# A sandwich block on one core: centred second-layer weights, the heavy bias by matmul, another last stage, one table set for Ln and Exp

## The diff under test

ScalarE is given the table set that holds both logarithm and exponential, at the start and after each group of Gelus. The loads that the build puts in by itself remain for functions that the current set lacks. Between routing groups the logarithm is replaced: VectorE takes the exponent bits of the sum for the new base and keeps the mantissa as the first factor of the next group; one logarithm is left, after the last group. The second-layer weights and biases are centred once, early, so that their outputs have no mean over the features. The heavy bias becomes a fifth accumulating matmul per tile. In the last stage VectorE does all routed sums; squares with an accumulated sum run on ScalarE (even rows) and VectorE (odd rows); VectorE does the norm's scale and the residual sum in one instruction per tile. GpSimd has no work there.

```diff
+                nc.scalar.preload_act_table_set(LOG_EXP)
                 input_roots(act, 0)
...
+                link(nc.vector.memset(w2l[0:LIGHT, 1, :], 0.0))
+                for w, mean in ((w2h, w2h_mean), (w2l, w2l_mean)):
+                    link(nc.vector.tensor_reduce(mean[:, :], w[:, :, :], AX.X, ALU.add))
+                    link(nc.vector.tensor_scalar(mean[:, :], mean[:, :], 1.0 / D, None, ALU.mult))
+                    nc.vector.tensor_tensor(w[:, :, :], w[:, :, :],
+                                            mean[:, :, None].to_broadcast(list(w.shape)), ALU.subtract)
...
-                for b in range(B):
-                    pool.wait_ge(s_ffc, 2 * (b + 1))
-                    nc.gpsimd.tensor_tensor(heavy[:, row, :], heavy[:, row, :],
-                                            b2[:, :, :].to_broadcast([P, QB, D]), ALU.add).then_inc(s_bias, 1)
-                pool.wait_ge(s_wcol, 1)
-                for k, b in enumerate(ROUTED_BY_POOL):
...
-                for b in range(0, B, 2):
-                    pool.wait_ge(s_on[0], b // 2 + 1)
-                    nc.gpsimd.tensor_tensor(heavy[:, row, :], heavy[:, row, :], x[:, row, :],
-                                            ALU.add).then_inc(s_fin[0], 1)
...
+                def squares(b):
+                    act.wait_ge(s_y, b + 1)
+                    for i in range(b * QB, (b + 1) * QB):
+                        ins = nc.scalar.activation(light[:, i, :], heavy[:, i, :], ACT.Square, accum_out=ss[:, i:i + 1])
+                    ins.then_inc(s_sqr, 1)
...
-                    act.wait_ge(s_r, 3 + 2 * r)
-                    n = GROUP_STEPS[r]
-                    nc.scalar.activation(ts[:, :], tt[:, n:n + 1], ACT.Ln, ...)
+                    nc.scalar.preload_act_table_set(LOG_EXP)
...
                     for t in range(QB):
+                        nc.tensor.matmul(psum[:, BANK_HEAVY, t * P:(t + 1) * P],
+                                         hid[0:LIGHT + 1, b % 2, 0, t * P:(t + 1) * P],
+                                         w2l[:, 1, :], start=True, stop=False)
...
+                def rebase(total):
+                    link(nc.vector.tensor_scalar(expo[:, :], total.bitcast(I32), 23, None, ALU.logical_shift_right))
+                    link(nc.vector.scalar_tensor_tensor(out=beta[:, :], in0=expo[:, :], scalar=LN2, in1=beta[:, :],
+                                                        op0=ALU.mult, op1=ALU.add))
+                def mantissa(total):
+                    link(nc.vector.tensor_scalar(tt[:, 0:1].bitcast(I32), total.bitcast(I32), MANTISSA, UNIT,
+                                                 ALU.bitwise_and, ALU.bitwise_or))
...
+                    rebase(total)
                     nc.vector.tensor_scalar(z[:, :], u[:, :], beta[:, 0:1], CLIP, ALU.subtract, ALU.min)\
                       .then_inc(s_r, 1)
-                    link(nc.vector.memset(tt[:, 0:1], 1.0))
+                    mantissa(total)
...
+                for h in range(2):
+                    for b in half(h):
+                        routed_sum(b)
+                    for b in half(h)[1::2]:
+                        ins = squares(b)
                     link(ins)
+                    dve.wait_ge(s_sqr, HALF_ROWS // 2 * (h + 1))
+                    nc.vector.tensor_scalar(vg[:, 0, tiles(h)], ss[:, tiles(h)], 1.0 / D, LN_EPS, ALU.mult, ALU.add)\
+                      .then_inc(s_ln[2], 1)
...
+                    for b in half(h):
+                        for i in range(b * QB, (b + 1) * QB):
+                            ins = nc.vector.scalar_tensor_tensor(out=heavy[:, i, :], in0=heavy[:, i, :],
+                                                                 scalar=vr[:, 0, i:i + 1], in1=x[:, i, :],
+                                                                 op0=ALU.mult, op1=ALU.add)
+                        ins.then_inc(s_fin, 1)
```

More of the change, by code:

```diff
@@ L8 @@
 U32 = mybir.dt.uint32
+I32 = mybir.dt.int32
 ALU = mybir.AluOpType
@@ L33 @@
 K_ROUTE = 8.0
+T_SHIFT = 16
 REBASE = 13
-T_SHIFT = 16
+K_BITS = 3
+EXP_BIAS = 127
+MANTISSA = 0x007FFFFF
+UNIT = 0x3F800000
 CLIP = 60.0
@@ L45 @@
 LN2 = 0.6931471805599453
-LOG_K = 2.0794415416798357
 LOG_SHIFT = 32
+LOG_EXP = "natural_log_exp_and_others"
 class Chain:
@@ L99, in program @@
         w2h = sb("w2h", [P, HC, D])
-        w2l = sb("w2l", [LIGHT + 1, D])
-        b2 = sb("b2", [P, 1, D])
+        w2l = sb("w2l", [LIGHT + 1, 2, D])
+        w2h_mean = sb("w2h_mean", [P, HC])
+        w2l_mean = sb("w2l_mean", [LIGHT + 1, 2])
         x = sb("x", [P, TILES, D])
@@ L191, in program @@
                   (b1c[0:LIGHT, 0:1], col(b1_l)), (b1c[:, 1:], b1_h.rearrange("(c p) -> p c", p=P)),
-                  (w2h[:, :, :], w2_h.rearrange("(c p) d -> p c d", p=P)), (w2l[0:LIGHT, :], w2_l),
-                  (w2l[LIGHT:LIGHT + 1, :], row(b2_l)),
-                  (b2[:, 0, :], row(b2_h).to_broadcast([P, D]))]
+                  (w2h[:, :, :], w2_h.rearrange("(c p) d -> p c d", p=P)), (w2l[0:LIGHT, 0, :], w2_l),
+                  (w2l[LIGHT:LIGHT + 1, 0, :], row(b2_l)), (w2l[LIGHT:LIGHT + 1, 1, :], row(b2_h))]
         with nc.Block() as block:
@@ L989, in program @@
         s_ffc = sem("s_ffc")
-        s_bias = sem("s_bias")
         s_hones = sem("s_hones")
@@ L996, in program @@
         s_wcol = sem("s_wcol")
[L997 to L1001, removed]
+        s_y = sem("s_y")
+        s_sqr = sem("s_sqr")
+        s_fin = sem("s_fin")
         s_out = sem("s_out")
@@ L1016, in program @@
             vt = tmp("vt", [P, 2, TILES])
-            nm = tmp("nm", [P, TILES])
+            ss = tmp("ss", [P, TILES])
             xr = tmp("xr", [P, TILES, D])
@@ L1034, in program @@
             beta = tmp("beta", [B, 1])
+            expo = tmp("expo", [B, 1], I32)
             ts = tmp("ts", [B, 1])
@@ L1060, in _ @@
                     nc.gpsimd.tensor_tensor(x[:, row, :], x[:, row, :], ao[:, row, :], ALU.add).then_inc(s_x2, 1)
-                for b in range(B):
-                    pool.wait_ge(s_ffc, 2 * (b + 1))
-                    row = slice(b * QB, (b + 1) * QB)
-                    nc.gpsimd.tensor_tensor(heavy[:, row, :], heavy[:, row, :],
-                                            b2[:, :, :].to_broadcast([P, QB, D]), ALU.add).then_inc(s_bias, 1)
-                pool.wait_ge(s_wcol, 1)
-                for k, b in enumerate(ROUTED_BY_POOL):
[L1068 to L1074, removed]
-                for b in range(0, B, 2):
-                    pool.wait_ge(s_on[0], b // 2 + 1)
-                    row = slice(b * QB, (b + 1) * QB)
-                    nc.gpsimd.tensor_tensor(heavy[:, row, :], heavy[:, row, :], x[:, row, :],
-                                            ALU.add).then_inc(s_fin[0], 1)
             @block.scalar
@@ L1170, in _ @@
                 nc.scalar.activation(e[:, :], z[:, :], ACT.Exp, accum_out=zsum[:, :]).then_inc(s_ra, 1)
-                act.wait_ge(s_ra, 1)
-                nc.scalar.activation(ts[:, :], zsum[:, :], ACT.Ln).then_inc(s_ra, 1)
                 done = 2
                 for r in range(REBASES):
-                    act.wait_ge(s_r, 2 + 2 * r)
+                    act.wait_ge(s_r, 2 + r)
                     nc.scalar.activation(f[:, :], z[:, :], ACT.Exp).then_inc(s_ra, 1)
@@ L1179, in _ @@
                     done += GELUS_BESIDE[r]
-                    act.wait_ge(s_r, 3 + 2 * r)
-                    n = GROUP_STEPS[r]
-                    nc.scalar.activation(ts[:, :], tt[:, n:n + 1], ACT.Ln,
-                                         scale=float(K_ROUTE ** -n * 2.0 ** -T_SHIFT)).then_inc(s_ra, 1)
-                act.wait_ge(s_r, 2 + 2 * REBASES)
+                    nc.scalar.preload_act_table_set(LOG_EXP)
+                act.wait_ge(s_r, 2 + REBASES)
+                nc.scalar.activation(ts[:, :], tt[:, GROUP_STEPS[-1]:GROUP_STEPS[-1] + 1], ACT.Ln,
+                                     scale=float(K_ROUTE ** -GROUP_STEPS[-1] * 2.0 ** -T_SHIFT)).then_inc(s_ra, 1)
+                act.wait_ge(s_r, 3 + REBASES)
                 nc.scalar.activation(e[:, :], z[:, :], ACT.Exp).then_inc(s_ra, 1)
@@ L1189, in _ @@
                 ff_copy(B - 1)
+                nc.scalar.preload_act_table_set(LOG_EXP)
                 for h in range(2):
+                    for b in half(h)[::2]:
+                        squares(b)
                     layer_norm(2, h)
-                for h in range(2):
-                    normed(h)
             @block.tensor
@@ L1243, in second_layer @@
                                                hid[0:LIGHT + 1, b % 2, 0, t * P:(t + 1) * P],
-                                               w2l[:, :], start=True, stop=True)
+                                               w2l[:, 0, :], start=True, stop=True)
                     ins.then_inc(s_ff, 1)
@@ L1252, in second_layer @@
                                                    hid[:, b % 2, 1 + c, t * P:(t + 1) * P], w2h[:, c, :],
```

(47 more changed lines are left out.)

## What the kernel has to compute

```
x = x + layernorm(differential_attention(layernorm(x)))        # 16 heads, causal
x = x + layernorm(ffn(layernorm(x)))

def ffn(x):                                  # light branch on every token, heavy branch on 128 of 512
    light = gelu(rms_norm(x, g_l) @ w1_l + b1_l) @ w2_l + b2_l       # 64 hidden
    s = x . routing_token
    b = -relu(s)
    for 50 steps:                            # EPS = 0.1, K_ROUTE = 8
        a = EPS * log(8) - EPS * logsumexp((s + b) / EPS)
        b = -relu(s + a)
    scores = exp((s + a + b) / EPS);  the 128 best tokens of each row are selected
    heavy = gelu(rms_norm(x, g_h) @ w1_h + b1_h) @ w2_h + b2_h       # 512 hidden
    return light + heavy * (score + (1 - score)) at the selected tokens, light elsewhere
```

## Where the time went without the edit

| what | before |
|---|---|
| median of 3 runs | 885.75 us (882.6 to 885.84) |
| the profiled execution: its own time, its span | 884.21 us, 882.4 us |
| busy PE, DVE, ACT, POOL | 702.9, 692.6, 543.7, 399.4 us |
| routing steps (L1394), 49 | 37.1 us, mean 756 ns |
| bias on GpSimd (L1064), 8 | 11.3 us, mean 1408 ns |
| table loads of ScalarE (L171, 173, 537, 539, 1088, 1096, 1149, 1172, 1176, 1182, 1185) | 34, of 1283 ns each |
| chain that ended last, share of the span | DVE 17%, PE 2%, ACT 2% |

### Its profile

One profiled execution on the slowest core, in us unless ns is written; L12 is line 12 of the kernel. 1 busy time (PEld: TensorE's weight loads), 2 busy tenths in 40 slices (PEclk: granted clock), 3 DMA queues, 4 the chain that ended last, 5 costly groups with the idle time before them and its releaser, 6 DMA issues. The chain is left out here.

```text
span 882.4 us, 24386 instructions
## 1 busy us (share of the span) xinstructions
PE 702.9 (80%) x7456; PEld 415.7 (47%) x7456; DVE 692.6 (78%) x1787; ACT 543.7 (62%) x1009; POOL 399.4 (45%) x975
## 2 busy tenths in 40 slices
PE   1867399999989989998998998999987756498910
PEld 1434265555545544554554554555542752366700
DVE  6674587889878877886986896889861589688997
ACT  1654126777757776775775775777776455477514
POOL 4464224556545554553653554555546322001143
PEclk9998658999989998997997997999989788699955
DMA  4799941221221221221221222122000000000003
GB/s 125 272 405 408 377 99 42 67 62 51 68 69 45 60 54 45 66 67 34 58 66 46 58 58 64 45 67 53 21 2 2 1 1 0 1 1 0 2 0 95
DMA packets 67658, 67.38 MB, mean 76 GB/s; under 512 B 10017, under 2 KB 58210, under 8 KB 67554
## 3 DMA queue, kind: packets, MB, share of 16 engines
q1 hardware_dynamic: 67554, 65.90, 23.8%
HBM read 33.23 MB, written 31.72 MB: 74 GB/s over the span
## 5 line engine op out<-in xcount | busy, mean ns | idle before, releaser
L906 DVE TENSOR_REDUCE nmax<-psum 128x1 f32<-128x512 f32 (+3 forms) x768 | 408.9, 593 | 79.8 <-PE psum L750 78.8
L877 ACT ACTIVATE probs<-psum 128x512 f32<-128x512 f32 x640 | 347.9, 597 | 156.7 <-PE psum L778 155.0
L683 POOL TENSOR_SCALAR_AFFINE_SELECT probs<-probs 128x256 f32<-128x256 f32 (+1 forms) x448 | 188.1, 440 | 220.3 <-ACT probs L877 220.1
L746 PE MATMUL psum<-k_st,q_st 48*128 48x512 bf16 (+3 forms) x1024 | 267.3, 319 | 15.4 <-DVE psum L956 13.8
L778 PE MATMUL psum<-q_st,k_st 51*128 51x512 bf16 (+3 forms) x1024 | 220.0, 311 | 22.4 <-issue 16.6
L748 PE MATMUL psum<-diag_r,diag_l 64*128 64x128 bf16 x1024 | 209.8, 227 | 0.0
L750 PE MATMUL psum<-diag_r,diag_l 64*128 64x64 bf16 x1024 | 187.2, 195 | 0.0
L795 PE MATMUL psum<-probs,v_aug 128*17 128x512 f32 (+3 forms) x2048 | 171.8, 456 | 1.2 <-POOL probs L683 1.2
L750 PEld LDWEIGHTS psum<-diag_r,diag_l 64*128 64x128 bf16 x1024 | 102.8, 101 | 42.8 <-issue 7.6
L778 PEld LDWEIGHTS psum<-q_st,k_st 51*128 51x128 bf16 x1024 | 70.0, 96 | 91.2 <-ACT probs L877 41.8
L748 PEld LDWEIGHTS psum<-diag_r,diag_l 64*128 64x128 bf16 x1024 | 100.4, 98 | 7.7 <-issue 1.1
(11 more groups left out here) (159 smaller groups left out, 875.0 us busy)
## 6 DMA issues: line engine op xcount, KB each, us to landing
q_st<-q_scratch SPq DMA_DIRECT2D x128, 96.0 KB, 2.3
k_st<-k_scratch SPq DMA_DIRECT2D x128, 96.0 KB, 2.4
q_scratch<-probs SPq DMA_DIRECT2D x16, 384.0 KB, 4.3
k_scratch<-probs SPq DMA_DIRECT2D x16, 384.0 KB, 4.1
v_scratch<-v_out SPq DMA_DIRECT2D x8, 544.0 KB, 5.5
v_aug<-v_scratch SPq DMA_DIRECT2D x64, 68.0 KB, 1.9
q_scratch<-probs SPq DMA_DIRECT2D x16, 256.0 KB, 4.3
k_scratch<-probs SPq DMA_DIRECT2D x16, 256.0 KB, 4.1
```

The costliest lines, as they stand in the source:

```text
L683: ins = nc.gpsimd.affine_select(out=v, in_=v, compare_op=ALU.is_ge, fill=0.0, base=0, pattern=[[0, v.shape[1]], [1, P]], channel_multiplie ...
L746: nc.tensor.matmul(bank[:, a * w:(a + 1) * w], q_st[r0:r0 + KR, s, qb * P:w], k_st[r0:r0 + KR, s, 0:w], start=True, stop=False)
L877: nc.scalar.activation(probs[:, p % 2, g, j % 2], psum[:, exp_bank(p, j), :], ACT.Exp, scale=SCALE).then_inc(s_prob, 1)
L906: nc.vector.tensor_reduce(nmax[:, p % 2, qb, combos[0]:combos[-1] + 1:2], bank[:, 0:len(combos) * w].rearrange("p (a n) -> p a n", n=w), A ...
```

## On the chip

New time over old: 0.9827, so faster.

The changed kernel takes 869.71 us (median of 4 runs, 868.75 to 870.8) against 884.95 us before, a ratio of 0.9827 with a 95% interval of 0.9802 to 0.9852: 15 us faster, near the upper end of the predicted range. A second time, beside other runs, it took 867.26 us against 885.32 (0.9785, 0.9756 to 0.9815).

A forecast was written before the change was run, and what follows sets the result against it. From 690 us VectorE was taken to set the pace, with ScalarE in its loop. Gains of 4.4 + 1.8 + 1.8 + 4.7 + 9.3 = 22 us led from 885.75 to about 863.5 us, range 858 to 870.

The forecast's parts named there:

- Last stage: Final stage, 37.7 us before: routed sums, squares, fused pass, roots' small operations and closing stretch total 28.4 us, gaining 9.3.
- the stretch behind the last sum: End of the last stage, from 877.6 to 882.4 us before; claimed to stay at 4.8 us.
- Table loads in the norms: Two layer-norm roots lose loads of 1.15 and 1.28 us, the heads' last roots two more counted as 2; gain 4.4.
- Routing: Routing groups: first rebase gains 1.8 us, three later ones together 1.8, steps and later passes without GpSimd's bias 4.7.
- the added matmuls stay behind slack: Routing: the matmuls added for the heavy bias were claimed to stay hidden, with no cost counted.
- VectorE sets the pace here: From 690 us on, the chain of waits is VectorE's but for ScalarE's roots and exponentials.
- Attention before that is untouched, and I give it nothing.: Before 690 us: no change counted; the centring falls into an 8.8 us idle stretch of VectorE near 95 us.
- The way to end slower: Attention: shared table set loaded anew in each of 64 passes, 82 us, giving about 945 us; slower had chance 0.03.

## Afterwards

### Why the prediction was right, and where it was not

The prediction was 863.5 us, a gain of 22 us, from five terms; measured are 869.71 us and, by the profiles' spans, a gain of 14.7. **The main cause of the gain is the last stage, 38.0 to 25.3 us, 12.7 us of it**: GpSimd, which slowed VectorE while it helped, is out of it, and the stage has fewer passes. By the rows of the two profiles 8.2 us of this lie in sums and statistics, 1.3 in norm and residual sum and 3.2 behind VectorE's last write. VectorE's statistics fell from 8.9 to 3.6 us, since outputs without a mean need only squares and ScalarE does half of them. Its routed sums fell from 11.2 us for 16 tiles to 8.6 us for all 32: eight tiles beside GpSimd had taken 9.0 us, eight without it 2.3. With the routed sums of four rows put back on GpSimd, two operations each, the stage took 29.0 us: eight tiles of VectorE's sums took 9.77 us beside GpSimd and 2.18 behind it. Of the 12.7 us that run shows 3.6 to 3.7; the rest is read from the rows and was not run apart.

- *Last stage, 9.3 us predicted, 12.7 measured.* Right in mechanism. The mis-sized terms: 32 tiles cost 8.6 us twice instead of 9.1, and the stretch behind the last sum, carried over as 4.8 us, is 2.8. In the kernel before, that stretch also held the stores of seven rows, which had waited for a sum that VectorE did last and moved together from 875.5 us on, at up to 350 GB/s; in the changed kernel the rows go out one by one from 856.8 us, and only the last is left at the end.
- *Table loads in the norms, 4.4 us predicted, 2.7 measured.* Taken out alone, the shared set made this stage 4.4 us longer against a profile of the changed kernel that had the same wait between TensorE and VectorE, and 7.0 against one without it. The step by which two loads between logarithm and exponential and two at the heads' roots are on the path held. The net 2.7 us of the first profile is less because that execution lost 2.6 us in an order of VectorE and GpSimd that the next one did not have; there the stage was 5.3 us shorter than before.
- *Routing, 1.8 + 1.8 + 4.7 = 8.3 us predicted, 5.5 measured, 4.3 in a second profile.* The steps beside GpSimd did fall from 1.62 to 0.68 us. The step that failed is "the added matmuls stay behind slack", and with it the premise that VectorE sets the pace here. TensorE had been busy for 72.1 of 82.1 us; the added matmuls cost it 0.89 us for each of eight rows while VectorE's share got shorter, and TensorE had no slack left: it was busy for 76.44 of 76.70 us, and VectorE waited 1.6 us for the last logarithm and 2.0 us for the transposed selection. With the bias matmuls left out these waits were 0.3 and 0.7 us and the stage took 73.5 us, 8.5 less than before: what the prediction had said for VectorE alone. In the second profile, 77.7 us, TensorE's granted clock rose from 1.2 to 2.4 GHz about 3 us later into the stage.
- *"Attention before that is untouched, and I give it nothing."* This step failed by the largest amount: attention's first score matmul came 5.8 us later (110.3 instead of 104.5 us). The instructions are nearly the same, and the centring did fall into idle time, but two new tiles of 32 bytes moved every later buffer by 64 bytes, and the scratch stores that bound the projections fell from 406 to 384 GB/s. With the two tiles allocated behind, and nothing else altered, the rate was 405 GB/s and the matmul came at 105.0 us. That kernel took 859.69 us (0.9697 of the kernel before), 7.6 to 10.0 less than the changed one; 5.3 to 6.0 of these are the earlier matmul, and 3.0 are two passes of attention at a higher granted clock, which the place of the tiles is not shown to cause. With 64 unused bytes put into the kernel before, ahead of the stores' source, it took 890.52 us against 886.39 and its matmul came at 110.5.
- *The way to end slower*, a load of the set in each of attention's passes, did not come: the changed kernel has 13 loads in all, and attention took 583.0 us against 582.6.

The time fell 0.3 us inside the range, and by luck, since errors of opposite sign met: 3.4 us too little in the last stage, and 5.8 in the projections, 2.8 in routing, 1.7 in the norms and 0.4 in attention too much.

### What to carry to other kernels

A new small tile ahead of large buffers can slow every transfer of those buffers: allocate small things behind them, and compare the transfer rate of stretches that the diff does not touch. Before matmuls are called free, subtract what the same change takes off the engine that hid them; the slack of the profile before is spent by both. A helper engine is worth its help less what it costs the engine beside it: read the same instruction with and without the helper in one timeline.

### What the hardware showed that was not expected

- The scratch stores of Q, K and V ran at 406 and 405 GB/s from buffers at multiples of 256 bytes and at 381 to 387 GB/s from buffers 64 bytes beyond, in the kernel before (387, with the source of Q and K alone moved) as in the changed one. The Trainium skill, DMA: Bandwidth & Descriptors, section "How a descriptor splits into AXI transactions", says that a read begins at the 256-byte boundary below its start and that the bytes ahead of the start cost beats too; the direction agrees with the rates here. An estimate by that page is 198 beats instead of 192 for a partition's three pieces of Q or K, 3%, while the rate measured here fell by 5%.
- One operation of VectorE on two tiles in SBUF, 128x128 each, took 0.27 us (4.29 / 16) with GpSimd idle and 1.2 us (9.77 / 8) beside it, more than four times as long. The Trainium skill, GPSIMD Engine Reference, section "8. Key points", says that the two engines share their access to SBUF and contend where VectorE has two inputs there; the trace agrees, with these numbers. Which of the two goes first was not fixed: in two executions of the changed kernel TensorE waited 3.00 and 1.22 us for the same head norm of VectorE, while GpSimd's two operations beside it took 3.83 and 4.91 us, and the stage took 72.6 and 70.0 us.
- Each table load took 1.28 us, and the next function followed at once. The Trainium skill, ScalarE: Activation LUTs, section "What ACT_TABLE_LOAD costs", has about 1283 ns for the load, which agrees; the further drain of about 1380 ns that it adds does not show as a gap in these timelines, and the measurement decides.
- The same two passes of attention took 14.84 us in two profiles of the changed kernel and 11.84 in that of the kernel whose two small tiles lie behind the large ones. TensorE's mean granted clock was 0.74 and 0.78 of full speed there and 0.96 and 1.00 here: sixteen matmuls took 2.33 us at 1.2 GHz and 1.27 at 2.4. A difference of 3 us between two profiles can be this.
